# A second key and value buffer, a new order of work in preparation, and other slots for the query work

## The diff under test

Three things change. The main loop's query work sits in other slots: the product is split over two slots and counted in `plan`'s load, the bias, square and sum come later, and so do the factor on GpSimd and the scaling on VectorE. Keys and values of a pair are scaled into one of two buffers in turn. In preparation each engine's list is reordered: the sums of squares come ahead of the key and value product, the product's two halves run inside the first attention chunk, `scaled` of the next pair moves between the steps of splitting the keys, and the second stack transpose with its copies moves into the next iteration.

```diff
--- before.py
+++ after.py
@@ -99,7 +99,7 @@
 T2_TURN, F1, Y1A, Y1B, Y1_TURN, Y1_COPY = 40, 42, 46, 50, (47, 51), (49, 53)
 F2, Y2, GATE2, MOB2_TANH, XO, XO_TURN = 50, 58, 60, 63, 68, 71
 
-Q_PE, Q_BIAS, Q_SQUARE, Q_SUM, Q_FACTOR, Q_SCALE = 20, 21, 22, 23, 24, 35
+Q_PE, Q_BIAS, Q_SQUARE, Q_SUM, Q_FACTOR, Q_SCALE = 26, 28, 29, 30, 41, 49
 
 BIAS = 1
 INPUTS = 2
@@ -111,7 +111,7 @@
 def fixed_costs():
 
     cost = [0.0] * TOK
-    for L, c in ((QT, 2), (Z_TURN, 1), (WO, DC), (T2_TURN, 1), (XO_TURN, 1), (O_TURN, 2), (F1, FC), (F2, FC),
+    for L, c in ((QT, 2), (Z_TURN, 1), (WO, DC), (T2_TURN, 1), (XO_TURN, 1), (O_TURN, 2), (F1, FC), (F2, FC), (Q_PE, DC),
                  (Y1_TURN[0], 2), (Y1_TURN[1], 2)):
         for n in range(c):
             cost[(L + n) % TOK] += 2
@@ -245,13 +245,14 @@
             return parts
 
 
-        wkv, xn, t1sq, y, ysq0, _, kf0, bkv, rest0, stack0 = carve(
+        wkv, xn, t1sq, y0, ysq0, _, kf0, bkv, rest0, stack0 = carve(
             DC * 2 * D, 2 * D, 2 * D, 4 * D, 2 * D, D, D, 2 * D, D, 3 * D)
+        y1st = sb("y1st", [P, 4 * D])
         wkv = wkv.rearrange("p (c n) -> p c n", c=DC)
         xn = xn.rearrange("p (e d) -> p e d", e=2)
         t1sq = t1sq.rearrange("p (e c t) -> p e c t", e=2, c=DC)
-        y = y.rearrange("p (e n) -> p e n", e=2)
-        bns = y[:, 0, 0:6 * TILES].rearrange("p (i n) -> p i n", n=6)
+        y = tuple(buf.rearrange("p (e n) -> p e n", e=2) for buf in (y0, y1st[:]))
+        bns = y[0][:, 0, 0:6 * TILES].rearrange("p (i n) -> p i n", n=6)
         hist_flat = hist[:].rearrange("p c n -> p (c n)")
         ysq = (ysq0, hist_flat[:, 0:2 * D])
         kf = (kf0, hist_flat[:, 2 * D:3 * D])
@@ -321,9 +322,9 @@
                 count[0] = 0
             return link, then, last, restart
 
-        def head(e, n, r0=0, r1=P):
-
-            return (y[r0:r1, e, n * D:(n + 1) * D].rearrange("p (h d) -> p h d", h=H),
+        def head(m, e, n, r0=0, r1=P):
+
+            return (y[m % 2][r0:r1, e, n * D:(n + 1) * D].rearrange("p (h d) -> p h d", h=H),
                     fac[r0:r1, e, n, :].rearrange("p (h o) -> p h o", o=1).broadcast_to([r1 - r0, H, HD]))
 
         def rows_of(v):
@@ -471,7 +472,7 @@
                 pool.wait_ge(s["fac_v"], m + 1)
                 for e in range(2):
                     for b in range(B):
-                        yv, fv = head(e, 1, b * TOK, (b + 1) * TOK)
+                        yv, fv = head(m, e, 1, b * TOK, (b + 1) * TOK)
                         vm = g.tensor_tensor(vals[e * TOK:(e + 1) * TOK, m, b, :, 0:HD], yv, fv, ALU.mult)
                         if b == 0:
                             link(vm)
@@ -607,10 +608,20 @@
                                            src[:, :, c, b * TOK:(b + 1) * TOK], ACT.Identity,
                                            bias=modT[:, 0, c, b:b + 1], scale=modT[:, 1, c, b:b + 1])
                 ins.then_inc(s["t1T_a"], 1)
+
+            def norms(m):
+
                 act.wait_ge(s["t1T_a"], m + 1)
                 wait(act, s["ss_pe"], m)
                 a.activation(t1sq[:], t1T[:, 2 * m:2 * m + 2, :, :], ACT.Square).then_inc(s["ss_a"], 1)
 
+            def kev(m, e):
+
+                act.wait_ge(s["kst_pe"], 4 * m + 2 * e + 1)
+                a.activation(kT[:, 0:8, :, (2 * m + e) * TOK:(2 * m + e + 1) * TOK],
+                             k_bank[0][:].bitcast(BF16)[0:96, :].rearrange("p (h b t) -> p h b t", h=8, b=B),
+                             ACT.Copy).then_inc(s["kev_a"], 1)
+
             def sums(m):
 
                 act.wait_ge(s["ss_pe"], m + 1)
@@ -621,7 +632,7 @@
 
                 act.wait_ge(s["y_v"], 2 * m + e + 1)
                 wait(act, s["red_v"], 2 * m + e - 1)
-                a.activation(ysq[e][:], y[:, e, :], ACT.Square).then_inc(s["sq_a"], 1)
+                a.activation(ysq[e][:], y[m % 2][:, e, :], ACT.Square).then_inc(s["sq_a"], 1)
 
             def query(i, L):
 
@@ -641,15 +652,23 @@
             def prepare(m, left):
                 if left:
                     modulated(m + 1)
+                    norms(m + 1)
+                if m:
+                    kev(m - 1, 1)
                 if m == 0:
                     query(1, Q_SQUARE)
-                for kc in CHUNKS.get(m, ()):
-                    for u in range(4):
-                        first_exp(kc, u)
+                chunks = CHUNKS.get(m, ())
+                for kc in chunks:
+                    first_exp(kc, 0)
+                    first_exp(kc, 1)
+                    if left and kc == chunks[0]:
+                        sums(m + 1)
+                    first_exp(kc, 2)
+                    first_exp(kc, 3)
+                if left and not chunks:
+                    sums(m + 1)
                 if left == 2 and m > 0:
                     normal(m + 2)
-                if left:
-                    sums(m + 1)
                 if m == 2:
                     att(0, Q1)
 
@@ -665,24 +684,22 @@
                     r_h = rest[e][:].rearrange("p (h o d) -> p h o d", h=H, o=1)
                     a.activation(stack[e][:, :, 3:5, :], r_h.broadcast_to([P, H, 2, HD]), ACT.Copy)\
                         .then_inc(s["k2_a"], 1)
-                for e in range(2):
-                    if left:
+                if left:
+                    for e in range(2):
                         squares(m + 1, e)
-                    act.wait_ge(s["kst_pe"], 4 * m + 2 * e + 1)
-                    a.activation(kT[:, 0:8, :, (2 * m + e) * TOK:(2 * m + e + 1) * TOK],
-                                 k_bank[0][:].bitcast(BF16)[0:96, :].rearrange("p (h b t) -> p h b t", h=8, b=B),
-                                 ACT.Copy).then_inc(s["kev_a"], 1)
                 if m == 0:
                     normal(2)
                 if m == 2:
                     att(0, QE)
                     att(0, QE + 1)
+                kev(m, 0)
 
             logs(0, 0, FIRST)
             act.wait_ge(s["st_g"], 2)
             normal(0)
             act.wait_ge(s["modT_v"], 2)
             modulated(0)
+            norms(0)
             normal(1)
             sums(0)
             for e in range(2):
@@ -809,6 +826,7 @@
                 parts(n, t, att, post, query)
 
             pairs(act, prepare)
+            kev(PAIRS - 1, 1)
             for u in range(4):
                 first_exp(KC - 1, u)
             walk(act, slot)
@@ -894,8 +912,8 @@
 
                 dve.wait_ge(s["c1_g"], m + 1)
                 dve.wait_ge(s["kv_pe"], 2 * m + e + 1)
-                wait(dve, s["v_g"], 2 * m + e - 1)
-                v.scalar_tensor_tensor(y[:, e, :], y_bank[e][:, :], c1[:, 2 * m + e:2 * m + e + 1], bkv[:],
+                wait(dve, s["v_g"], 2 * m + e - 3)
+                v.scalar_tensor_tensor(y[m % 2][:, e, :], y_bank[e][:, :], c1[:, 2 * m + e:2 * m + e + 1], bkv[:],
                                        ALU.mult, ALU.add).then_inc(s["y_v"], 1)
 
             def query(i, L):
@@ -931,10 +949,14 @@
             def prepare(m, left):
 
                 n4 = nw[:, 0, :].rearrange("p (e n) -> p e n", e=2)
+                if m:
+                    kev(m - 1, 0)
                 for e in range(2):
                     dve.wait_ge(s["sq_a"], 2 * m + e + 1)
                     v.tensor_reduce(n4[:, e, 0:N], ysq[e][:].rearrange("p (h d) -> p h d", d=HD), AX_X, ALU.add)\
                         .then_inc(s["red_v"], 1)
+                if m:
+                    kev(m - 1, 1)
                 dve.wait_ge(s["red_v"], 2 * m + 2)
                 for e in range(2):
                     ins = v.tensor_reduce(n4[:, e, N:N + 2], n4[:, e, 0:N].rearrange("p (n h) -> p n h", n=2),
@@ -947,6 +969,7 @@
                 rsqrt(nw[:, 1, :], nw[:, 0, :], nw[:, 2, :], nw[:, 3, :].bitcast(I32))
 
                 r4 = nw[:, 1, :].rearrange("p (e n) -> p e n", e=2)
+                wait(dve, s["v_g"], 2 * m)
                 link(v.tensor_scalar(fac2[:], r4[:, :, N:N + 2], RHO * RADIUS, RHO, ALU.mult, ALU.min))
                 for e in range(2):
                     f2 = fac2[:, e, :].rearrange("p (n o) -> p n o", o=1).broadcast_to([P, 2, H])
@@ -955,11 +978,13 @@
                 ins.then_inc(s["fac_v"], 1)
                 dve.wait_ge(s["fac_v"], m + 1)
                 for e in range(2):
-                    yk, fk = head(e, 0)
+                    yk, fk = head(m, e, 0)
                     v.tensor_tensor(kf[e][:].rearrange("p (h d) -> p h d", h=H), yk, fk, ALU.mult).then_inc(s["f_v"], 1)
                 if m == 2:
                     att(0, Q1 + 1)
                 for e in range(2):
+                    if left:
+                        scaled(m + 1, e)
                     dve.wait_ge(s["k1_a"], 2 * m + e + 1)
                     v.tensor_tensor(rest[e][:].rearrange("p (h d) -> p h d", h=H),
                                     kf[e][:].rearrange("p (h d) -> p h d", h=H),
@@ -970,10 +995,6 @@
                     dve.wait_ge(s["k2_a"], 2 * m + e + 1)
```

(79 more changed lines are left out.)

## What the kernel has to compute

```python
def logmap0(x): n = norm(x); return arctanh(clip(n)) * x / n
def expmap0(v): n = norm(v); return tanh(n) * v / n
def plin(x, w, b): return expmap0(logmap0(x) @ w + b)

ada = t_emb @ w_ada + b_ada
sh_msa, sc_msa, g_msa, sh_mlp, sc_mlp, g_mlp = split(ada, 6)
xm = expmap0(layer_norm(logmap0(x)) * (1 + sc_msa) + sh_msa)
q, k, v = (to_heads(plin(xm, w, b)) for w, b in ((w_q, b_q), (w_k, b_k), (w_v, b_v)))
attn = softmax(logmap0(q) @ logmap0(k).T / sqrt(HD))
attn_out = plin(from_heads(expmap0(attn @ logmap0(v))), w_o, b_o)
x1 = mobius_add(x, expmap0(g_msa * logmap0(attn_out)))
xm = expmap0(layer_norm(logmap0(x1)) * (1 + sc_mlp) + sh_mlp)
ff = plin(plin(xm, w_f1, b_f1), w_f2, b_f2)
y = x + mobius_add(x1, expmap0(g_mlp * logmap0(ff)))
# recurrence over the 1024 tokens, one after the other
h[t] = tanh(y[t] @ Wx + b + h[t-1] @ Wh)
out = y + h
```

## The kernel as it stood

| | before |
|---|---|
| time, median of 3 runs | 1393.19 us (1392.74 to 1396.32) |
| profiled execution | 1398.04 us, its span 1396.3 us |
| granted TensorE clock, mean | 0.956 of full speed |
| busy share of the span | PE 87%, PEld 56%, DVE 45%, ACT 48%, POOL 31% |
| chain that ended last, by engine | PE 47%, DVE 18%, ACT 14%, POOL 13%, issue 8% |
| recurrence's 1024 tanh, first and last start | 272.6 us and 1391.1 us |

### One profiled run, no edit

How to read it: one execution, slowest core, us unless ns; L and a number is a source line. 1 busy time by engine, 2 the same in 40 slices (tenths; PEclk the granted TensorE clock), 3 DMA queues, 4 the chain that set the end, 5 groups by cost and what they waited for, 6 DMA issues and landing times.

```text
span 1396.3 us, 77321 instructions
## 1 busy us (share of the span) xinstructions
PE 1217.3 (87%) x35224; PEld 781.8 (56%) x35224; DVE 629.4 (45%) x2439; ACT 665.5 (48%) x2211; POOL 427.1 (31%) x1359
## 2 busy tenths in 40 slices
PE   5877777989898989898989898989898989988886
PEld 3344455556666665656565656565656565644433
DVE  4564443335444444444545454544454444444332
ACT  2456555445454555555555555555555555532211
POOL 4512124242424242424242424242424242323100
PEclk9889878899999999999999999999999999999999
DMA  6200000000000000000000000000000000000000
GB/s 171 76 1 1 2 5 3 10 4 10 10 10 10 10 10 10 10 10 10 10 11 10 10 10 9 10 9 10 10 10 10 10 10 8 12 9 9 5 8 6
DMA packets 16188, 19.81 MB, mean 14 GB/s; under 512 B 3570, under 2 KB 14962, under 8 KB 15860
## 3 DMA queue, kind: packets, MB, share of 16 engines
q1 hardware_dynamic: 13824, 12.59, 3.2%
q10 hardware_dynamic: 2036, 2.27, 0.6%
HBM read 10.66 MB, written 2.10 MB: 9 GB/s over the span
## 4 chain that ended last, share of the span: by engine, by line
PE 47%; DVE 18%; ACT 14%; POOL 13%; issue 8%; DMA 1%; ACTq 0%; DVEq 0%; POOLq 0%
PE bank L1442 19%; DVE bank L1135 8%; PE bank L1331 6%; ACT hist L799 5%; PE bank L1215 4%; PE bank L1368 4%; PE bank L1355 3%; PE bank L1235 3%; PE bank L1203 3%; POOL nq L403 3%; POOL scal L403 3%; ACT xp_buf L718 3%; ACT t1T L606 1%; PE bank L1209 1%; ACT kT L672 1%
## 5 line engine op out<-in xcount | busy, mean ns | idle before, releaser
L1135 DVE STREAM_TRANSPOSE bank<-bank 128x64 f32<-128x64 f32 x1024 | 271.2, 265 | 570.2 <-PE bank L1442 563.5
L1442 PE MATMUL bank<-wh,hist 128*16 128x64 f32 x16384 | 433.3, 224 | 97.7 <-ACT hist L799 69.3
L799 ACT ACTIVATE hist<-bank 128x4 f32<-128x4 f32 x1024 | 178.4, 174 | 578.2 <-DVE bank L1135 569.6
L1442 PEld LDWEIGHTS bank<-wh,hist 128*16 128x16 f32 x16384 | 262.0, 97 | 315.5 <-ACT hist L799 276.6
L718 ACT ACTIVATE xp_buf<-bank 128x512 f32<-128x512 f32 x480 | 283.8, 593 | 6.4 <-PE bank L1355 5.6
L1368 PE MATMUL bank<-xp_buf,vals 128*17 128x64 f32 x7680 | 221.9, 226 | 0.3 <-issue 0.2
L1355 PE MATMUL bank<-qT,kT 96*128 96x64 bf16 x3840 | 201.8, 197 | 15.9 <-ACT xp_buf L718 7.7
L1355 PEld LDWEIGHTS bank<-qT,kT 96*128 96x128 bf16 x3840 | 151.2, 100 | 58.0 <-ACT xp_buf L718 32.1
L1215 PE MATMUL bank<-ident_bf 128*128 128x128 bf16 (+3 forms) x692 | 169.6, 304 | 2.4 <-ACT ss L618 2.4
L1331 PE MATMUL bank<-wf,work 128*32 128x256 f32 x2048 | 160.0, 386 | 3.3 <-ACT work L761 3.3
L1368 PEld LDWEIGHTS bank<-xp_buf,vals 128*17 128x17 f32 x7680 | 132.2, 98 | 24.2 <-issue 3.1
(11 more groups left out here) (218 smaller groups left out, 1236.8 us busy)
## 6 DMA issues: line engine op xcount, KB each, us to landing
wf<-in_L_cond_w_f_dram SPq DMA_DIRECT2D x2, 1024.0 KB, 6.2
work<-in_x_dram SPq DMA_DIRECT2D x32, 64.0 KB, 2.2
work<-work SPq DMA_DIRECT2D x16, 128.0 KB, 2.0
out_dram<-work SPq DMA_DIRECT2D x64, 32.0 KB, 1.7
xp_buf<-in_x_dram SPq DMA_DIRECT2D x2, 768.0 KB, 18.8
wf<-in_L_cond_w_ada_dram ACTq DMA_DIRECT2D x2, 512.0 KB
xp_buf<-in_x_dram SPq DMA_DIRECT2D x2, 256.0 KB, 4.1
wf<-in_L_cond_w_ada_dram ACTq DMA_DIRECT2D x2, 256.0 KB
```

Source lines behind the costliest of these rows:

```text
L799: a.activation(hist[:, :, ROWS * (t + 1):ROWS * (t + 1) + B], z[:, 64:128].rearrange("p (c r) -> p c r", c=2)[:, :, B * m:B * m + B], ACT. ...
L1135: v.transpose(z[:, 64:128], z[:, 0:64]).then_inc(s["tr_v"], 1)
L1442: mm = t_.matmul(z[32 * j:32 * j + ROWS, 0:64], hist[:, c, base:base + ROWS], wh[:, c, 64 * j:64 * j + 64], start=False, stop=(c == 1 and ...
```

## Measured

The edit saved 3.9% of the run time.

The kernel after takes 1338.22 us (median of 4 runs, 1336.46 to 1338.78), the kernel before 1392.97 us in the same comparison: a ratio of 0.9607, 95% interval 0.9577 to 0.9637, or 54.8 us less. The profiled execution took 1336.46 us with a span of 1334.7 us.

A forecast was written before the change was run, and what follows sets the result against it. The prediction took preparation and the main loop's wait for GpSimd to be bound by hand-overs between engines. 20 us from preparation plus 26 from the wait minus 4 charged gave 42 off 1393: 1351 us, range 1333 to 1371.

The forecast's parts named there:

- 26 us off the end: Main loop: VectorE's 30.2 us of waits for GpSimd before the logarithm nearly go, perhaps 26 us coming off the end.
- the clock only for preparation: Preparation: where TensorE stays busier, its clock may also hold better; no separate size given.
- The charge for the moved work: Main loop: query reduction ahead of the logarithm, scaling beside an eviction, redrawn score slots cost 0.3 us a tile, 4 us in all.
- The term put at nothing: Main loop: splitting the query product over two slots is worth little; no number given.
- Preparation, the size: Preparation, up to about 200 us: the shortened chain round TensorE, ScalarE and VectorE takes about 20 us off.
- Letting the product run while ScalarE takes exponentials: Preparation: key and value product overlaps ScalarE's exponentials; one of three reasons for about 20 us, not sized separately.
- Scaling into a second buffer: Preparation: VectorE scales keys and values one phase earlier; one of three reasons for about 20 us, not sized separately.
- Taking one of two transpose-and-copy turns off the pair's end: Preparation: one turn leaves the chain's end; one of three reasons for about 20 us, not sized separately.
- The estimate by pairs: Preparation: 3 to 4 us off each of four pairs with attention chunks, 2 to 3 us for three others.

## Review

### Why the time fell inside the range, and which reasons did not hold

**The main cause.** The larger part of the gain, 31.0 of 54.8 us, comes from one piece of work in another place. GpSimd executes its list in order, and the query factor's power (3.10 us on 17 columns) stood between two links of the chain that every tile's result goes through. Statistics that were ready at 1066.35 us found GpSimd free only at 1068.44 us, VectorE then waited 1.96 us for the logarithm, and behind VectorE stood the recurrence's next transpose. With only the factor and its scaling put 17 and 14 slots later, VectorE's waits at that place fell from 30.2 to 2.4 us and the kernel from 1393.9 to 1362.9 us. With the query product split and the scores dealt out anew, but the factor left where it was, the wait stayed at 30.2 us and the kernel took 1388.2 us. The Trainium skill, page "PSUM — Partial Sum Buffer", section "Engine vs sequencer instructions", says that GpSimd's queue is strictly first in, first out; the trace agrees, with ready statistics left for 2.1 us behind work that nobody needed yet.

**The size of that step.** The prediction counted 26 us off the end for the 30.2 us of wait. Of these, 25.2 us stood inside the recurrence, and with the factor moved the wait's own slot gained 23.9 us (37.0 to 13.1 over 13 tiles); of the other 5.0 us, ahead of the recurrence, 2.6 us went. So 26 us was about right for the wait. What it left out is what the wait did afterwards: TensorE ran empty for 2.11 us, in nine of the 13 tiles the granted clock behind it fell (0.71 and 0.72 for 6 us in the tile shown), and the next five slots cost another 8.5 us over the 13 tiles (76.0 to 67.5). That it was the clock is shown by the other four tiles, which had the same wait, kept 1.00 and lost nothing there. The prediction named the clock only for preparation.

**The charge for the moved work.** The prediction took 4 us off for the query's reduction and scaling at new places. That was nearly enough: slots 38 and 39, where the scaling now meets an eviction, cost 4.4 us more over the 13 tiles, and slot 18, where the reduction now stands right ahead of the logarithm, 1.2 us more than with only the factor and scaling moved (13.1 to 14.3).

**The term put at nothing.** Splitting the query product was called worth little, without a reason. All of that product in one slot had cost 1.82 us for a step of 1.01 us, and with the product split and moved that slot fell to 1.19 us, 8.4 us over 13 tiles. After the reduction's 1.2 us and small change, some 6 us of the total are left of it (54.8 less 31.0 and 17.7). With the product split and the wait still in place the steps fell by only 1.6 us, because the clock now fell behind the wait in all 13 tiles and took most of it back; why it did is not shown. The kernel after has 7.4 us less in its steps than the one with only factor and scaling moved (1091.9 to 1084.5).

**Preparation, the size.** Predicted were 20 us, measured 17.7 us with the new preparation and the old main loop (1376.2 against 1393.9 us). With the reasons as they came out, that closeness is in part luck.

**Preparation, the reasons.** Three were given, and one carried most of it. Letting the product run while ScalarE takes exponentials was put first; with the product ahead of the chunks again the kernel took 1337.6 us in one run, no longer than with it inside. In that run the granted clock of preparation was 0.91 against 0.89, so a worth of some 2 us may be hidden, not the main part. Scaling into a second buffer was put second; with one buffer the ratio to the kernel before was 0.960, against 0.961 with two. Taking one of two transpose-and-copy turns off the pair's end was put last; with that turn put back the kernel took 1354.1 us, 15.9 us more by the medians and 13 us by the ratios to the kernel before. The stretch from the first copy of the keys into the stack to the next modulation grew by 17.2 us over six pairs, some 4.5 us of which belong to one product at a low clock. The estimate by pairs was not borne out: pairs with attention chunks were to gain most, 3 to 4 us, but that turn costs 1.8 us in each of the three that another modulation follows, and 3.8, 6.4 (1.8 without the slow product) and 1.6 us in the three pairs without chunks. Not tried by themselves are the scaling moved to an earlier place and the sums of squares taken ahead of the product, which every one of these kernels keeps; the few us that the turn leaves over are theirs, the overlap's or noise.

**The sum.** 20 + 26 - 4 = 42 us was predicted and 54.8 us came. Two things that had no term make 16.9 us, the clock behind the wait (8.5 us) and the query product's own slot (8.4 us). Against them stand 2.3 us in preparation, 1.6 us of moved work and 1.4 us in other slots; these pieces come from different runs and come within about 1 us of the 12.8 us between. The time stayed inside the range only because that reached 18 us below its centre. Neither missing term had been priced, so this much was luck.

### What to carry to other kernels

Where an engine's wait ends with another engine that had been busy, look at what that engine did while the data lay ready: work for a later tile that stands in the list ahead of a link of the critical chain can simply go where nobody waits for its engine. Price such a wait with what follows it, because a hole on TensorE can lower its clock for the slots behind it, as it did in nine tiles of 13 here. In a chain that goes round several engines, what counts is the hand-overs between the last result of one round and the first step of the next; overlapping long work with other long work won nothing that the one run without it could show, moving one short turn of transpose and copy past that point won 13 to 16 of 17.7 us.

### What the runs showed of the hardware

A hole of 2.11 us on TensorE could be enough to lower its clock: the granted clock was 1.00 in the stretch with the hole's start, 0.71 and 0.72 in the next two stretches of 3 us, and 32 matmuls took 1.06 us instead of 0.64 us. It was not certain: with the same wait nine tiles of 13 lost the clock and four kept it, and in the kernel with only the query product split all 13 lost it. With the wait gone slots 19 to 23 had 1.00 in every tile.

The clock also makes one trace of preparation a poor measure. Unchanged code took 138.4, 136.1 and 134.6 us between the same two instructions in three executions, with granted clocks of 0.86, 0.89 and 0.90 over that stretch. The same product of a pair took 6.41 us at 0.57 and, one pair later, 3.68 us at 1.00. Two single traces put preparation's gain at 26.6 us (first tanh at 272.6 and 246.0 us); the medians of the kernel with only preparation changed put it at 17.7 us.
